# Second attention of a four-stage kernel: f32 scores, context products on 64 rows, head transposes and normalisation moved

### What does this kernel compute?

```python
# x (64, 64, 256), ctx_1024 (64, 64, 128); H = 16 heads, D = 128, inner = 2048
def _L1_xattn_ref(hidden_states, encoder_hidden_states, Wq, Wk, Wv, Wo, gq, gk):
    q = (hidden_states @ Wq).reshape(B, Sq, H, D)
    k = (encoder_hidden_states @ Wk).reshape(B, Skv, H, D)
    v = (encoder_hidden_states @ Wv).reshape(B, Skv, H, D)
    q = rmsnorm(q, gq)
    k = rmsnorm(k, gk)
    scores = jnp.einsum('bqhd,bkhd->bhqk', q, k) * scale
    attn = jax.nn.softmax(scores, axis=-1)
    out = jnp.einsum('bhqk,bkhd->bqhd', attn, v)
    out = out.reshape(B, Sq, H * D)
    return out @ Wo
...
x = x + _L1_xattn_ref(_layernorm(x, axis=-1), ctx_1024, ...)
```

### What does the change do?

Queries and keys are no longer split into f16 halves: they are transposed in f32 (8 transposes a chunk in place of 16 in f16), and each score is one f32 product in place of three in f16. The gains of both norms are applied as a per-partition scale when the transposed keys are copied out of PSUM. The context is kept without zeros; the products of even heads use rows 0 to 63 and those of odd heads rows 64 to 127, and write two different banks, which the transposed probabilities share. Keys and queries are normalised separately, each with its own logarithm and exponential. Head transposes of a chunk move into the step that projects it, and the pipeline is one step shorter.

```diff
-        gain = sb("c_gain", [P, HD1])
+        gain = sb("c_gain", [P, 2])
...
-        id16 = sb("c_id16", [P, P], F16)
...
-        ctx_z = sb("c_ctx_z", [P, 2, 2, 2, CD])
+        ctx_k = sb("c_ctx_k", [P, 2, 2, CD])
...
-        qk_p = sb("c_qk_p", [P, 2, 2, 2, CH * HD1], F16)
-        qkT = sb("c_qkT", [P, 2, 2, CH, P], F16)
-        zero = sb("c_zero", [P, 1])
...
-        b_q, b_k, b_s, b_pT, b_pc, b_out = (ps("c_b_" + n) for n in ("q", "k", "s", "pT", "pc", "out"))
+        b_q, b_k, b_s, b_out = (ps("c_b_" + n) for n in ("q", "k", "s", "out"))
         b_t = [ps(f"c_b_t{i}") for i in range(2)]
-        names = ("zero_set", "xT_whole", "xT_high", "xT_split", "qk_done", "sq_done", "ssq_done", "lns_done", "inv_done",
-                 "norm_done", "k_high", "q_high", "part_split", "t_done", "t_used", "s_done", "max_done", "sub_done", "exp_done",
+        b_pc = ps("c_b_pc", (P, 2 * BANK))
+
+        half = CH // 2 * P
+        b_pT = b_pc[:, half:2 * half]
+        pc_heads = [b_pc[:, 0:half], b_pc[:, 3 * half:4 * half]]
+        pc_both = b_pc[:, :].rearrange("p (g r) -> p g r", g=4)[:, 0:4:3, :].rearrange("p e (i n) -> p e i n", i=CH // 2)
+
+        def both_heads_of_pair(tile):
+            return tile[:, :, :].rearrange("p (i e) n -> p e i n", e=2)
...
-        TAIL = 5
+        TAIL = 4
...
             def transpose_heads(ch):
-                if ch.c == 1 and before(ch.t, T - 1):
-                    have(pe, s["xT_whole"], ch.t + 2)
                 for i in (1, 0):
-                    have(pe, s["part_split"], 2 * ch.n + 2 - i)
+                    have(pe, s["norm_done"], 2 * ch.n + 2 - i)
                     have(pe, s["t_used"], 2 * ch.n - i)
-                    for part in range(2):
-                        for h in range(CH):
-                            at = (part * CH + h) * (P // 2)
-                            mm = pe.transpose(b_t[i][:, at:at + P // 2].bitcast(F16), qk_p[:, ch.c % 2, i, part, h * HD1:(h + 1) * HD1], id16[:, :])
+                    if i == 0 and ch.c == CHUNKS - 2 and before(ch.t, T - 1):
+                        have(pe, s["xT_whole"], ch.t + 2)
+                    for h in range(CH):
+                        mm = pe.transpose(b_t[i][:, h * P:(h + 1) * P], qk[:, i, h * HD1:(h + 1) * HD1], ident[:, :])
                     mm.then_inc(s["t_done"], 1)
 
             def scores(ch):
@@ -1220,13 +1222,13 @@
                 for h in range(CH):
                     for b in range(2):
                         seq = slice(b * SEQ, (b + 1) * SEQ)
-                        for m, (x, y) in enumerate(SPLITS):
-                            mm = pe.matmul(b_s[seq, h * SEQ:(h + 1) * SEQ], qkT[:, 0, x, h, seq], qkT[:, 1, y, h, seq], start=(m == 0), stop=(m == 2))
+                        mm = pe.matmul(b_s[seq, h * SEQ:(h + 1) * SEQ], qkT[:, 0, h, seq], qkT[:, 1, h, seq], start=True, stop=True)
                 mm.then_inc(s["s_done"], 1)
 
             def transpose_probs(ch):
                 have(pe, s["pn_done"], ch.n + 1)
                 have(pe, s["pT_used"], ch.n)
+                have(pe, s["pc_split"], ch.n)
                 for i in range(CH // 2):
                     mm = pe.transpose(b_pT[:, i * P:(i + 1) * P], pn[:, 2 * i:2 * i + 2, :], ident[:, :])
                 mm.then_inc(s["pT_done"], 1)
@@ -1237,10 +1239,11 @@
                     have(pe, z_in[slot], 16 * (ch.t - slot) + 32)
                 have(pe, s["pT_used"], ch.n + 1)
                 have(pe, s["pc_split"], ch.n)
-                for hp in range(2):
-                    for b in range(2):
-                        out = b_pc[:, :].rearrange("p (i e b q) -> p i e b q", i=CH // 2, e=2, b=2)[:, :, hp, b, :]
-                        mm = pe.matmul(out, ctx_z[:, slot, hp, b, :], probT[:, :, b * SEQ:(b + 1) * SEQ], start=True, stop=True)
+                for b in range(2):
+                    for hp in range(2):
+                        rows, seq = slice(hp * SEQ, (hp + 1) * SEQ), slice(b * SEQ, (b + 1) * SEQ)
+                        out = pc_heads[hp].rearrange("p (i b q) -> p i b q", i=CH // 2, b=2)[:, :, b, :]
+                        mm = pe.matmul(out, ctx_k[rows, slot, b, :], probT[rows, :, seq], start=True, stop=True)
                 mm.then_inc(s["pc_done"], 1)
 
             def project_output(ch):
@@ -1256,20 +1259,20 @@
             transpose_inputs(0, 0)
 
             def step(ch, slot):
-                if ch.back(2).real:
-                    transpose_heads(ch.back(2))
                 if ch.real:
                     project(ch)
+                if ch.back(1).real:
+                    scores(ch.back(1))
+                if ch.back(3).real:
+                    weigh_context(ch.back(3), slot if ch.c >= 3 else 1 - slot)
+                if ch.c == CHUNKS - 2 and before(ch.t, T - 1):
+                    transpose_inputs(ch.t + 1, 1 - slot)
                 if ch.back(4).real:
                     project_output(ch.back(4))
-                if ch.back(3).real:
-                    transpose_probs(ch.back(3))
-                if ch.c == CHUNKS - 2 and before(ch.t, T - 1):
-                    transpose_inputs(ch.t + 1, 1 - slot)
+                if ch.real:
+                    transpose_heads(ch)
                 if ch.back(2).real:
-                    scores(ch.back(2))
-                if ch.back(3).real:
-                    weigh_context(ch.back(3), slot if ch.c >= 3 else 1 - slot)
+                    transpose_probs(ch.back(2))
...
-            def squares(ch):
-                for i, bank in ((1, b_k), (0, b_q)):
-                    have(act, s["qk_done"], 2 * ch.n + 2 - i)
-                    have(act, s["ssq_done"], 2 * ch.n - i)
-                    act.activation(sq[:, i, :], bank[:, :], ACT.Square).then_inc(s["sq_done"], 1)
-
-            def inverse_norms(ch):
-                have(act, s["ssq_done"], 2 * ch.n + 2)
-                act.activation(lns[:, :], ssq[:, :], ACT.Ln, bias=eps_col[:, 0:1], scale=1.0 / HD1).then_inc(s["lns_done"], 1)
-                have(act, s["lns_done"], ch.n + 1)
-                have(act, s["norm_done"], 2 * ch.n)
-                act.activation(inv[:, :], lns[:, :], ACT.Exp, scale=-0.5).then_inc(s["inv_done"], 1)
-
-            def high_keys(ch):
-                have(act, s["norm_done"], 2 * ch.n + 1)
-                have(act, s["t_done"], 2 * ch.n - 3)
-                act.copy(qk_p[:, ch.c % 2, 1, 0, :], qk[:, 1, :]).then_inc(s["k_high"], 1)
-
-            def copy_heads(ch, i):
-                have(act, s["t_done"], 2 * ch.n + 2 - i)
+            def squares(ch, i, bank):
+                have(act, s["qk_done"], 2 * ch.n + 2 - i)
+                have(act, s["ssq_done"], 2 * ch.n - i)
+                act.activation(sq[:, i, :], bank[:, :], ACT.Square).then_inc(s["sq_done"], 1)
+
+            def inverse_norms(ch, i):
+                heads = slice(i * CH, (i + 1) * CH)
+                have(act, s["ssq_done"], 2 * ch.n + 2 - i)
+                act.activation(lns[:, heads], ssq[:, heads], ACT.Ln, bias=eps_col[:, 0:1], scale=1.0 / HD1).then_inc(s["lns_done"], 1)
+                have(act, s["lns_done"], 2 * ch.n + 2 - i)
+                have(act, s["norm_done"], 2 * ch.n - i)
+                act.activation(inv[:, heads], lns[:, heads], ACT.Exp, scale=-0.5).then_inc(s["inv_done"], 1)
+
+            def copy_keys(ch):
+                have(act, s["t_done"], 2 * ch.n + 1)
                 have(act, s["s_done"], ch.n)
-                act.copy(qkT[:, i, :, :, :].rearrange("p a h n -> p (a h n)"), b_t[i][:, :].bitcast(F16)).then_inc(s["t_used"], 1)
+                act.activation(qkT[:, 1, :, :].rearrange("p h n -> p (h n)"), b_t[1][:, :], ACT.Copy, scale=gain[:, 0:1]).then_inc(s["t_used"], 1)
+
+            def copy_queries(ch):
+                have(act, s["t_done"], 2 * ch.n + 2)
+                act.copy(qkT[:, 0, :, :].rearrange("p h n -> p (h n)"), b_t[0][:, :]).then_inc(s["t_used"], 1)
 
             def exponent(ch):
                 have(act, s["sub_done"], ch.n + 1)
@@ -1315,57 +1317,51 @@
             def copy_probs(ch):
                 have(act, s["pT_done"], ch.n + 1)
                 have(act, s["pc_done"], ch.n)
-                act.copy(probT[:, :, :].rearrange("p i n -> p (i n)"), b_pT[:, 0:CH // 2 * P]).then_inc(s["pT_used"], 1)
+                act.copy(probT[:, :, :].rearrange("p i n -> p (i n)"), b_pT).then_inc(s["pT_used"], 1)
 
             def high_contexts(ch):
                 have(act, s["pc_done"], ch.n + 1)
                 have(act, s["m_used"], ch.n)
-                act.copy(pc[0][:, :, :].rearrange("p h n -> p (h n)"), b_pc[:, :]).then_inc(s["pc_high"], 1)
+                act.copy(both_heads_of_pair(pc[0]), pc_both).then_inc(s["pc_high"], 1)
 
             whole_inputs(0)
             high_inputs(0)
 
             def step(ch, slot):
-                if ch.back(4).real:
-                    high_contexts(ch.back(4))
-                if ch.back(3).real:
-                    exponent(ch.back(3))
```

(140 more changed lines are left out.)

### What does the profiler show before the change?

The page is one execution under the profiler, slowest core; times in us unless marked ns, Lnnn a source line. Parts: engine busy times, 40 slices in busy tenths (PEclk is TensorE's granted clock), DMA queues, the critical chain, the costliest instruction groups (busy, mean ns, idle before and its releaser), DMA issues. The chain is left out here.

```text
span 1926.2 us, 48916 instructions
## 1 busy us (share of the span) xinstructions
PE 1729.9 (90%) x17312; PEld 1451.6 (75%) x17312; DVE 1334.4 (69%) x3040; ACT 1179.9 (61%) x2166; POOL 940.5 (49%) x890
## 2 busy tenths in 40 slices
PE   4788888877999998599999999999999999799896
PEld 3666666655888887488888888888888888788564
DVE  5999999966444443587787787777877887455332
ACT  3777777754222322488888888888888887345121
POOL 2666677754000000366666666666666665106564
PEclk9999999978999999799999999999999999779898
DMA  5000000005000000500000000000000000104441
GB/s 160 7 7 5 5 5 5 3 2 179 1 0 0 0 0 2 167 9 14 14 14 14 14 7 14 14 14 14 12 8 14 14 14 7 20 14 138 125 124 58
DMA packets 67332, 59.58 MB, mean 31 GB/s; under 512 B 16347, under 2 KB 63199, under 8 KB 66625
## 3 DMA queue, kind: packets, MB, share of 16 engines
q1 hardware_dynamic: 61840, 45.69, 8.3%
q0 software_dynamic: 5424, 13.01, 2.1%
HBM read 41.85 MB, written 18.65 MB: 31 GB/s over the span
## 5 line engine op out<-in xcount | busy, mean ns | idle before, releaser
L1428 POOL TENSOR_TENSOR c_qk_p<-c_qk,c_zero 128x512 f16<-128x512 f32 x128 | 133.1, 1040 | 266.6 <-PE c_b_t L1214 149.0
L1309 ACT COPY c_qkT<-c_b_t 128x1024 f16<-128x1024 f16 x256 | 255.5, 999 | 0.0
L1358 DVE TENSOR_REDUCE c_ssq<-c_sq 128x4 f32<-128x512 f32 x256 | 173.5, 683 | 84.2 <-ACT c_sq L1292 80.6
L1252 PEld LDWEIGHTS c_b_out<-c_wm,c_pc 128*128 128x128 f32 x1536 | 198.1, 188 | 19.6 <-DVE c_pc L1387 5.8
L1252 PE MATMUL c_b_out<-c_wm,c_pc 128*128 128x256 f32 x1536 | 203.9, 282 | 5.1 <-DVE c_pc L1387 3.3
L1201 PE MATMUL c_b_q<-c_wq,c_xT 128*128 128x512 f32 x768 | 201.9, 399 | 0.0
L1365 DVE SCALAR_TENSOR_TENSOR c_qk<-c_b_k,c_inv,c_gain 128x128 f32<-128x128 f32 x512 | 144.2, 344 | 83.1 <-ACT c_inv L1299 83.1
L1201 PEld LDWEIGHTS c_b_q<-c_wq,c_xT 128*128 128x128 f32 x768 | 146.8, 191 | 34.8
L1243 PE MATMUL c_b_pc<-c_probT,c_ctx_z 128*128 128x128 f32 x1024 | 147.4, 287 | 9.3 <-issue 5.1
L841 ACT ACTIVATE b_sg<-b_gate 128x512 f32<-128x512 f32 x64 | 38.3, 599 | 191.1 <-PE b_gate L779 191.0
L1430 POOL TENSOR_TENSOR c_qk_p<-c_qk,c_qk_p 128x512 f16<-128x512 f32 x128 | 151.1, 1181 | 0.0
(11 more groups left out here) (284 smaller groups left out, 4557.0 us busy)
## 6 DMA issues: line engine op xcount, KB each, us to landing
expert_rows_in<-blank_row SPq DMA_DIRECT2D x39, 128.5 KB, 2.9
d_ring<-expert_rows_in SPq DMA_DIRECT2D x36, 128.5 KB, 2.1
x_sb<-in_x SPq DMA_DIRECT2D x4, 1024.0 KB, 9.0
c_ctx_z<-in_ctx SPq DMA_DIRECT2D x64, 64.0 KB, 2.3
token_base<-x_sb SPq DMA_DIRECT2D x8, 512.0 KB, 3.1
a_ctx<-in_ctx SPq DMA_DIRECT2D x32, 64.0 KB, 1.8
next_weights<-in_L_xattn_Wo SPq DMA_DIRECT2D x1, 2048.0 KB, 8.3
next_weights<-in_L_xattn_Wq SPq DMA_DIRECT2D x1, 2048.0 KB, 12.6
```

What stands on the lines that cost most here:

```text
L1252: mm = pe.matmul(b_out[:, 0:D], pc[a][:, h, :], wm[b][:, ch.c * CH + h, :], start=(ch.c == 0 and h == 0 and m == 0), stop=(ch.c == CHUNKS ...
L1309: act.copy(qkT[:, i, :, :, :].rearrange("p a h n -> p (a h n)"), b_t[i][:, :].bitcast(F16)).then_inc(s["t_used"], 1)
L1358: dve.tensor_reduce(ssq[:, i * CH:(i + 1) * CH], sq[:, i, :].rearrange("p (h d) -> p h d", d=HD1), AX.X, ALU.add).then_inc(s["ssq_done"], 1)
L1428: pool.tensor_tensor(high[:, 0], qk[:, 0, :], zero[:, :].broadcast_to([P, CH * HD1]), ALU.add).then_inc(s["q_high"], 1)
```

### How fast was the old version?

| | value |
|---|---|
| median of 3 runs | 1929.58 us |
| profiled execution | 1928.03 us |
| its span | 1926.2 us |
| busy share of the span | PE 90%, PEld 75%, DVE 69%, ACT 61%, POOL 49% |
| stretch 1000 to 1500 us, inside the second attention | 76 chunks, 6.58 us each |
| ScalarE in that stretch, mean ns of one | square 599, logarithm 311, exponential of it 208 |
| VectorE, `c_pc` from `c_b_pc` in that stretch | 680 ns |
| ScalarE, `c_qkT` from `c_b_t`, and cast to f16 of `c_qk` | 999 ns twice a chunk, 619 ns once |
| TensorE, from the first product of keys to the first of the output (1202.55 to 1204.72 us) | 2.17 us |
| TensorE, from the transposed probabilities to the next group (1206.26 to 1206.57 us) | 0.31 us |
| GpSimd, the three f16 splits of a chunk | 1040, 1182, 1169 ns |

### Faster or slower?

New time over old: 1.0288, so slower.

The changed kernel took 1986.15 us (median of 4 runs, 1981.68 to 1988.82) against 1930.32 us for the kernel before beside it: 1.0288 times as long, 95% interval 1.0265 to 1.031. It got 56 us slower. The profiled execution has a span of 1986.9 us.

What follows compares the result with a forecast made beforehand. TensorE was taken to bound the second attention at 6.58 us a chunk; its step would fall to 6.2 us, taken as 6.35 us. Saving 0.23 us times 128 chunks, 29 us, gave 1900 us, range 1870 to 1945.

Steps and rivals of the forecast that it cites:

- That the second attention is bound by TensorE: Second attention: TensorE busy 494.94 of 500 us, 6.58 us a chunk, so only what its step loses counts.
- Context products 0.5 us cheaper: Second attention, TensorE: 1.16 us of context products lose about 0.5 us, as even and odd heads use separate rows and banks.
- Scores 0.1 us dearer: Second attention, TensorE: scores go from 0.57 us to 0.6 to 0.7 us, as 16 f32 passes of 64 columns.
- Head transposes unchanged: Second attention, TensorE: 16 f16 transposes take 1.06 us, eight f32 ones took 1.07 us in the first attention; no change.
- TensorE's own step at 6.2 us: Second attention: TensorE's work for one chunk falls by about 0.4 us, to 6.2 us.
- Not all of it arrives: Second attention: head transposes wait behind a 3.2 us chain; with transposes, next projection and hand-overs, 6.1 to 6.4 us a step.
- The copy that some tiles add: Second attention: in some tiles a copy adds to the chain that holds the step; no size of its own given.
- The strongest way to the other side: Second attention: f32 weight loads don't overlap, context products stay 1.16 us, scores about 1.4 us; about 2030 us; slower given 0.16.

### Why was the prediction wrong?

The main cause of the measured outcome: in the new order TensorE waits on itself. The weighed contexts leave PSUM in two parts, a high part that ScalarE copies and a low part, the difference, that VectorE writes after it; the output products read both from one buffer, `c_pc`, with one slot. The output products of one chunk have to end before ScalarE may overwrite that slot for the next, VectorE follows, and only then may TensorE write the transposed probabilities, because they now share a bank with the context products. With a second slot for the split contexts, and nothing else changed, the kernel took 1868.77 us in place of 1986.15 us, 61 us below the kernel before (1930.00 us in those runs). So the wait cost 117 us, and the rest of the change was worth 61 us. The loop of the second attention, from the first product of queries to the last, took 899.8 us with one slot and 787.0 us with two (794.0 to 1581.0 us). With one slot kept, but the zero-padded context and a bank for the transposed probabilities alone put back, the kernel took 1944.07 us: 42 us less than as changed, though its context products are dearer.

- **That the second attention is bound by TensorE: right, but not free of stops.** Before, it was busy 494.94 of 500 us, 6.58 us a chunk; with the second slot 499.95 of 500 us, 6.17 us a chunk. The busy share of the kernel before hides a short stop, which shows only at the weight loads of the scores (1000 to 1500 us; the last two columns are the idle time before them and its releasers):

```profile
L1224 PEld LDWEIGHTS c_b_s<-c_qkT 128*64 128x64 f16 x1824 | 35.3, 112 | 13.0 <-ACT c_qkT L1309 9.8 <-issue 3.2
```

In 57 of 76 chunks they waited for ScalarE's copy of the transposed heads, which took 1.00 us; the tail of the transposed probabilities, counted as busy, covers that wait.
- **Context products 0.5 us cheaper: right in kind, too large.** They were sized, in busy time, by eight f32 passes of the first attention, 0.66 us, whose neighbours alternate between halves of the array's columns, where the context products alternate between halves of its rows. In busy time the forecast nearly came out (1.16 to 0.71 us). But the tail of a group overlaps the next group, and from start to start the products took 0.99 us before (1200.69 to 1201.68 us) and 0.65 us after: 0.34 us less. Of that the separate rows and banks are worth 0.26 us: with zeros in the new order of work it is 0.91 us, a factor of 1.4. The Trainium skill, "TensorEngine Tiling (Array Packing)", under "When to Use Tiling", counts a contraction of 64 as twofold row tiling; for these f32 passes of 128 columns the traces show 1.4.
- **Scores 0.1 us dearer: only in busy time. Head transposes unchanged: right.** The busy time of the scores went from 0.57 to 0.69 us, but from start to start it is 0.60 us before and 0.61 us after. The transposes went from 1.06 to 1.04 us, and from start to start 0.87 us both times.
- **TensorE's own step at 6.2 us: the number is right, its terms in part by luck.** It is 6.17 us a chunk once nothing stops it, 0.41 us less than before. The forecast was 0.5 us less for the context products and 0.1 us more for the scores. As means over 1000 to 1500 us, from start to start, the context products gave 0.34 us and the transposed probabilities 0.17 us (0.34 us to the next group before, 0.17 us with the second slot), which the forecast did not price; most likely it comes from the short stop named above, which is gone, and from another group that now follows. The projections of keys and queries took 0.11 us more (2.17 us before, 1202.55 to 1204.72; 2.28 us with the second slot, 1202.29 to 1204.57). No run takes these parts of the 61 us apart; they are read from the traces.
- **Not all of it arrives, since a chain of squares and normalisation holds the step at 6.1 to 6.4 us: wrong, and this is the step that failed.** The chain was taken as square, reduction, logarithm, exponential, normalisation, low half of the contexts. That the transposed probabilities wait for the low half was seen; what the low half waits for was not. Two links were left out: the copy of the contexts' high half (0.59 us), and ahead of it the wait of that copy for the output products, which stands in the diff's context as `have(act, s["m_used"], ch.n)`. In the trace after, the normalisation of the queries ended at 1201.96 us, in time; the low half began at 1202.92 us, held not by the normalisation but by the high half, which had been released at 1202.30 us by the end of the output products. From there 0.59 us, 0.69 us and the hand-overs bring the transposed probabilities to 1203.76 us, while TensorE had nothing left to do but 0.87 us of head transposes. A step, the work of one chunk on TensorE, came to 7.04 us, not 6.35. The copy that some tiles add was named too: TensorE did wait for it once a tile, 0.85 us, but only because it stood behind the same release. With that copy put first on ScalarE the kernel took 1981.19 us, and the wait for the low half came in every chunk instead.
- **The strongest way to the other side, f32 weight loads that don't overlap, about 2030 us: it did not happen.** Context products got cheaper, and scores dearer by only 0.12 us of busy time. The slowdown came from a wait that the prediction had not priced. The price of this rival does not follow from its words either: if each of 16 score passes cost what each of eight context passes had (1.16 us for the eight), the scores would take 2.3 us, not 1.4.
- **In the kernel before, the same single slot cost nothing.** There the context products stood at the end of TensorE's step and the output products in its middle, and the transposed probabilities had a bank to themselves. The copy of the contexts (L1323) waited for nothing, since the output products of the chunk before, which read the slot, had ended at 1199.82 us. From the timelines of the kernel before:

```profile
1198.24 1.58 PE L1252 MATMUL c_b_out<-c_wm,c_pc 128*128 128x256 f32 x12
...
1200.69 1.16 PE L1243 MATMUL c_b_pc<-c_probT,c_ctx_z 128*128 128x128 f32 x8
...
1202.17 0.58 ACT L1323 CAST c_pc<-c_b_pc 128x512 fp32r<-128x512 f32 x1
...
1203.40 0.68 DVE L1387 TENSOR_TENSOR c_pc<-c_b_pc,c_pc 128x512 fp32r<-128x512 f32 x1
...
1204.72 1.57 PE L1252 MATMUL c_b_out<-c_wm,c_pc 128*128 128x256 f32 x12
```

In that window (1000 to 1500 us) PE's whole list of waits is 3.2 us of issue, time in which it waited for nothing that the profile shows. The kernel before with a second slot was not run.

On why the bank is not simply shared without a wait: the Trainium skill, "PSUM — Partial Sum Buffer", "PSUM bank collisions raise a hardware error", says that two engines must not access the same bank and the same group of 32 partitions at the same time. No run here shows it; the kernel keeps the order with its semaphores, and a version without that order was not run.

### What carries over to other kernels?

When a pipeline's order is changed, follow for each copy out of PSUM not only what produces its input but what last reads the place it writes: a release that was a step old can become the engine's newest work, and the bottleneck then waits on itself. A buffer that is shared and a buffer with one slot may each be harmless alone; here removing either recovered time (42 us for the shared bank, net of dearer products, and 117 us for the single slot), and only with the second slot was the kernel faster than before. Fewer busy us on the bounding engine arrive only as far as no new wait takes their place. And a price read from busy time is best checked from start to start: the busy time of a group contains a tail that the next group overlaps.

### What did the runs show of the hardware?

- A stop of TensorE costs more than the idle time in the profile: 0.85 us from start to start where 0.68 us is shown, since the matmul tail of 0.17 us counted as busy has nothing beside it. Over 71 chunks the shown idle time was 0.69 us a chunk, and the step got 0.87 us shorter without it. A short stop can be hidden whole: before, the scores' weight loads waited 9.8 us in 57 chunks for ScalarE, and the list of PE's waits shows none of it.
- Eight f32 passes of products that alternate between halves of the rows, and between two banks, take 0.65 us where eight on all rows and in one bank take 0.91 us; each pass by itself is about as long (median 272 and 275 ns), so the gain is overlap. Rows and banks were changed together, so their shares are not shown.
- Eight f32 transposes of 128x128 follow each other in 0.87 us (1201.28 to 1202.15 us with the second slot), as fast as sixteen in f16 (1201.68 to 1202.55 us before), so splitting into halves had won no time there.
- Sixteen f32 score passes of 64 columns take 0.61 us from start to start (1204.57 to 1205.18 us with the second slot), about as long as the 24 in f16 had in their place (1200.09 to 1200.69 us: 0.60 us).
